# Attention and mixture-of-experts block on one core: scores in two pairs of banks, rows turned by DMA as 16-bit parts, output projections and stores of rows at later steps

## The chip, the cores and the metric

The kernel runs on one core of a Trainium2 chip. The core has a matrix engine (TensorE, PE in the profile; PEld is its loading of weights), a vector engine (DVE), a scalar engine (ACT), GpSimd (POOL) and a queue engine (SP), each with its own instruction stream; they meet only at semaphores. DMA queues move data between the chip's memory (DRAM) and SBUF. TensorE writes to PSUM, which has 8 banks of 512 f32 per partition. The metric is the device time of one launch in microseconds (us).

## The reference

```python
x = x + attn(layernorm(x))        # x: 16 batches x 512 tokens x 256 channels, 16 heads of 16
# attn: qkv = x @ W_attn + b_attn; rotate q, k (angle by head);
#       att = softmax(causal(q k^T / sqrt(16))); y = att v; return y @ W_proj + b_proj
x = x + ffn(layernorm(x))
# ffn: shared SwiGLU(256 -> 512 -> 256) plus the top 2 of 8 experts (same size), chosen by
#      softmax(layernorm(x) @ gate_w.T), weighted by the normalised probabilities
```

All tensors are f32. The kernel makes f32 products out of 16-bit (or fp32r) ones: a value is split in a high and a low part, and high*high + low*high + high*low are summed in PSUM (`products`).

## The kernel before, in words

The program has two halves. The second one (shared expert, routing, experts) begins after the attention and is not touched by the change, apart from the variance that it reads. The first half is attention over 16 batches of 512 tokens. It is a software pipeline written out by hand: `body(b, ...)` is one batch, and has 4 groups of heads (g = 0 to 3) with 5 steps each (s = 0 to 4), so 20 steps. I write a step as (g,s). Every engine runs through the same 20 steps in its own stream, and what stands where is set by a table of steps (`QK = ...`, `PROJ = ...`). The engines wait for each other at semaphores alone, in the order of their streams.

In each step there is a unit of the softmax:

1. `scores`: PE computes the scores of one unit (512 columns for two heads) into the pair of banks `pair_s`, adds the causal mask (L1648, L1668), and DVE takes the row maxima out of PSUM (`row_max`, L1162 to L1168). There is one pair, so scores of the next unit wait for the maxima of this one.
2. Once per group, PE turns the maxima (`maxima`, L1681), ACT writes them out as a 16-bit row (`shift_rows`, L896), and SP copies the row under the q operand (`load_shift`, L454).
3. `shifted`: PE computes the scores transposed with the maximum subtracted into `pair_t` (L1695), ACT takes the exponential (L887), POOL zeroes what lies beyond the diagonal (`select`, L689), and PE multiplies by v (`mix`, L1721) in four pieces.

Before, the row of maxima is made at step 0 of the next group, copied at step 2 and used from step 3 on (`LAG = 8`).

Beside this, for the next batch: load x, normalise its rows (ACT, L841), turn them on PE (`transpose_xn`, L1577), copy the high part (ACT, L850) and the low part (DVE, L1069), then 4 projections to q and k (`project_qk`) and 2 to v (`project_v`), all at L1586 through `products`, with fp32r operands. q and k are split in f16 parts by POOL (L663, L668), stored to DRAM and loaded back as operands (SP, `store_qk` L432, `load_qk` L446: 24 loads a batch).

And for the batch before: the mixed output is turned (`transpose_o`, L1737), divided by the sums (DVE, L1177, L1180), turned again (`transpose_y`, L1745), copied (ACT, L945), projected (`project_out`, L1756, plain f32), added to x (`residual`, L1191), normalised, split and stored (`store_half`, L485). The banks for this side work are `ps_q` (projections of q, k, v and transposes of x), `ps_y` (turned o and y) and `ps_m` (maxima, output projection).

Of the kernel before, what the change touches and what calls it, by code (L numbers as in the profile page):

```python
# [6 lines left out]
F32 = mybir.dt.float32  # L7
F32R = mybir.dt.float32r
# [8 lines left out]
P = 128  # L17
# [26 lines left out]
def build(nc, x, w_attn, b_attn, w_proj, b_proj, ln_scale, ln_bias, gate_w, Wg, Wu, Wd, sWg, sWu, sWd, rope, out):  # L44
# [41 lines left out]
    with ExitStack() as ctx:  # L86
# [9 lines left out]
        def sem(name):  # L96
# [4 lines left out]
        bank = [pair_s[:, 0], pair_s[:, 1], pair_t[:, 0], pair_t[:, 1]]  # L101
        bank += [ctx.enter_context(nc.psum_tensor(f"bank{i}", [P, 512], F32)) for i in range(4, 8)]
        ps_s, ps_t, ps_o, ps_q, ps_m, ps_y = bank[0:2], bank[2:4], bank[4], bank[5], bank[6], bank[7]
# [4 lines left out]
        var_all = sb("var_all", [P, TILES], F32)  # L108
# [30 lines left out]
        wah = sb_a("wah", [P, 2, 3 * C], F32R)  # L139
        wal = sb_a("wal", [P, 2, 3 * C], F32R)  # L140
        wp = sb_a("wp", [P, 2, C], F32)
        bcol = sb_a("bcol", [P, 4], F32)
        qk_max = sb_a("qk_max", [P, 2], F32)
        qk_top = sb_a("qk_top", [P, 2], F32)
        qk_inv = sb_a("qk_inv", [P, 2], F32)
        qk_scale = sb_a("qk_scale", [P, 2], F32)
        exp_scale = sb_a("exp_scale", [P, 1], F32)
        rope_t = early[:, 9 * C:15 * C].rearrange("p (a k n) -> p a k n", a=2, k=3)
# [7 lines left out]
        xh = sb_a("xh", [P, 2, T], F32R)  # L156
        xl = sb_a("xl", [P, 2, T], F32R)
# [12 lines left out]
        y_t = sb_a("y_t", [P, 2, 2, P], F32)  # L170
# [3 lines left out]
        mvb = sb_a("mvb", [P, 2, 2], F32)  # L174
# [4 lines left out]
               for k in range(2)]  # L179
# [69 lines left out]
                 "xn_done shift_done xnT_in xh_done xl_done qk_in qkf_done qkh_done qkl_done v_in v_done "  # L249
                 "s_in max_done m_in m_done mrow_in t_in exp_done sel_done pv_in o_done "  # L250
                 "ot_in y_done yT_in yT_done pr_in x1_done xb_done "
# [12 lines left out]
        x_loaded = [S["x_in0"], S["x_in1"]]  # L264
        x1_stored = [S["x1_out0"], S["x1_out1"]]
# [3 lines left out]
        XN_BANK, QK_BANK, V_BANK = (ps_q, ps_y), (ps_s[0], ps_s[1], ps_o, ps_q), ps_t  # L269
# [6 lines left out]
        LAG, MAXIMA, M_ROWS, M_SP, O_OUT = 8, 0, 1, 2, 3  # L276
        MIX = (0, 2, 2, 3)
        XN_T, XN_HIGH, XN_LOW = ((0, 1), (0, 2)), ((0, 1), (0, 2)), ((0, 1), (0, 3))
        QK, QK_ROWS = ((0, 4), (1, 4), (2, 4), (3, 1)), ((1, 0), (2, 0), (3, 0), (3, 4))
        QK_HIGH, QK_LOW = ((1, 1), (2, 1), (3, 1), (0, 0)), ((1, 2), (2, 2), (3, 3), (0, 1))  # L280
        V_PROJ, V_PROJ_B, VALUES = ((1, 2), (2, 1)), ((1, 3), (2, 1)), ((1, 3), (2, 3))
        QK_STORE, QK_LOAD = ((2, 3), (0, 2)), ((2, 3), (0, 3))
        STATS, VARIANCE, RSTD, SHIFT = ((1, 0), (1, 2)), (1, 4), (1, 4), (2, 1)
        NORMALISE = ((2, 2), (2, 3), (2, 3), (3, 3))
        O_T = ((1, 4), (2, 2), (3, 2), (0, 1))
        DIVIDE = ((2, 1), (2, 2), (3, 2), (0, 2))
        Y_T, Y_OUT = ((2, 3), (0, 3)), ((3, 1), (0, 4))
        PROJ, PROJ_B = ((3, 3), (1, 1)), ((3, 4), (1, 1))
        X_BIAS = ((1, 4), (2, 0), (2, 3), (2, 4))
        X1, X1_STATS, X1_VARIANCE = ((3, 4), (1, 1)), ((0, 0), (1, 2)), ((0, 4), (2, 4))  # L290
        RSTD_B, ROWS = ((0, 4), (3, 0)), ((1, 3), (3, 1))
        HIGH, LOW = ((1, 4), (3, 1)), ((2, 0), (3, 3))
        XRES, ROWS_OUT = (1, 2), ((2, 2), (3, 4))
# [8 lines left out]
        def half_lag(j, *tables):  # L302

            lag, before = head_lag(PROJ_B, j), PROJ_B[j]
# [115 lines left out]
        def _(sp):  # L420
            def load_x(b, par):
                sp.dma_start(x_in[:, par], xv[b]).then_inc(x_loaded[par], 16)

            def store_qk(n, par, j):
# [40 lines left out]
            sp.dma_start(wp[:], w_proj.rearrange("(k p) n -> p k n", p=P)).then_inc(S["const_in"], 16)  # L465
            sp.wait_ge(S["k_filled"], 1)
            for j in range(2):
                store_qk(0, 0, j)
                for third in range(3):
                    for a in range(2):  # L470
                        load_qk(0, 0, j, third, a)
            sp.dma_start(gate_t[:], gate_w).then_inc(S["misc_in"], 16)
# [15 lines left out]

            def body(b, par, cur, prev, prev2, nxt, nxt2):
                if nxt2:  # L490
                    sp.wait_ge(S["xn_done"], b + 1)
                    sp.sem_inc(S["sp_passed"], 1)
                    load_x(b + 2, par)
                for g in range(NG):
                    G = 4 * b + g
                    has1 = (cur or g < 1) and (prev or g >= 1)
                    for s in range(UN):
                        if s == M_SP and has1:
                            load_shift(G - 1, par if g >= 1 else 1 - par, (g - 1) % 4)
                        for j in range(2):  # L500
                            late = QK_LOW[2 * j + 1] < QK[2 * j + 1]
# [7 lines left out]
                        if prev and (g, s) == XRES:  # L509
# [3 lines left out]
                            sp.dma_start(xres[:], xv[b - 1]).then_inc(S["res_in"], 16)  # L513
                        for j, bp in halves_here((g, s), ROWS_OUT, b, prev, prev2):
                            store_half(bp, j)
# [10 lines left out]
            def logit_columns(q):  # L526

                if q == 0:
                    sp.wait_ge(S["xn_done"], NB)
                    sp.wait_ge(S["stats_taken"], NB)  # L530
                elif q == 2:
                    sp.wait_ge(S["xnT_in"], 2 * NB)
# [76 lines left out]
        def _(pool):  # L609
# [16 lines left out]

            pool.wait_ge(S["pool_const"], 2)
            input_rstd(0)

# [26 lines left out]
            input_rstd(1)  # L656

# [13 lines left out]
            def residual_rstd(bp, j):  # L671
                pool.wait_ge(S["varb_done"], 2 * bp + j + 1)
                pool.sem_inc(S["pool_passed"], 1)
                nc.gpsimd.tensor_tensor(rstdb[:], mvb[:, :, 1], neghalf[:, 0:2],
# [1297 lines left out]
```

## Time and profile before

| | |
|---|---|
| median of 3 runs | 1636.59 us (1631.31 to 1638.87) |
| the profiled execution | 1636.21 us, span 1634.5 us |
| PE busy | 1507.8 us (92%) |
| DVE busy | 1045.8 us (64%) |
| POOL busy | 894.7 us (55%) |
| ACT busy | 828.1 us (51%) |
| TensorE clock granted, mean | 0.975 |

The page of the profile cuts the span in 40 slices. The attention takes slices 2 to 18 (up to about 760 us), the slices about 760 to 815 us are its end and the start of the routing, and the rest is the second half, in which PE is busy throughout. In the attention PE, DVE, ACT and POOL all show high shares, so the shares alone do not tell what a batch waits for.

### The profile page before, as it was taken

The page shows a single profiled execution, that of the slowest core. Times are in us where ns is not written, and L with a number is a line of the kernel's source. Part 1 is how long each engine was busy: PE and PEld are TensorE (multiplying, and loading weights), DVE is VectorE, ACT ScalarE, POOL GpSimd, SP SyncE. Part 2 cuts the span into 40 slices and gives each one's busy share as a digit, 9 for nine tenths or more (in the row PEclk, how much of TensorE's full clock was granted, in tenths as well). Part 3 has the DMA queues.
Part 4 walks back from the last instruction along what each step waited for, and adds up shares of the span by engine and source line. Part 5 has one row for each costly group of instructions (what it writes and reads, how often), then busy time and mean ns, then how long its engine had stood idle before and what let it go on. Part 6 is the DMA issues. An engine that isn't in the chain of part 4 may idle for free.

```text
span 1634.5 us, 41525 instructions
## 1 busy us (share of the span) xinstructions
PE 1507.8 (92%) x14714; PEld 1100.9 (67%) x14716; DVE 1045.8 (64%) x1828; ACT 828.1 (51%) x1252; POOL 894.7 (55%) x1121
## 2 busy tenths in 40 slices
PE   3689999999999999987599999999999999999996
PEld 2345555555555555543577888888888898888885
DVE  7567888888888888876468887753333333333332
ACT  1266767666666666655223235544444444444442
POOL 2144555555555555543130777747666666666663
PEclk9699999999999999998699999999999999999998
DMA  2333333333333333334857854446766666766573
GB/s 82 99 92 92 118 99 115 108 105 117 99 105 110 111 105 110 99 116 93 181 155 193 226 124 105 106 105 102 105 104 99 99 101 101 102 99 104 96 104 46
DMA packets 283157, 181.03 MB, mean 111 GB/s; under 512 B 160626, under 2 KB 273650, under 8 KB 282963
## 3 DMA queue, kind: packets, MB, share of 16 engines
q1 hardware_dynamic: 244370, 130.25, 31.7%
q0 software_dynamic: 30016, 35.55, 15.1%
q10 hardware_dynamic: 8576, 12.58, 2.5%
q8 instruction: 129, 2.11, 0.6%
q14 instruction: 66, 0.53, 0.1%
HBM read 83.91 MB, written 60.17 MB: 88 GB/s over the span
## 4 chain that ended last, share of the span: by engine, by line
PE 69%; DVE 10%; DMA 6%; SPq 5%; issue 3%; ACT 3%; POOL 3%; ACTq 0%; POOLq 0%; DVEq 0%
PE bank L1586 21%; PE pair_s L1860 13%; PE bank L1721 7%; PE bank L1860 6%; PE pair_t L1860 6%; PE pair_s L1648 4%; SPq L446 3%; PE pair_t L1695 3%; PE bank L1756 3%; DMA qk_d<-qkl 2%; ACT prob L887 2%; DVE early L1507 1%; PE pair_s L1668 1%; PE bank L1737 1%; DMA k_op<-qk_d 1%
## 5 line engine op out<-in xcount | busy, mean ns | idle before, releaser
L887 ACT ACTIVATE prob<-pair_t 128x1024 f32<-128x1024 f32 x320 | 327.5, 1024 | 230.2 <-PE pair_t L1695 225.1
L689 POOL TENSOR_SCALAR_AFFINE_SELECT prob<-prob 128x256 f32<-128x256 f32 (+1 forms) x448 | 198.1, 456 | 331.1 <-ACT prob L887 323.5
L812 POOL DMA_INDIRECT out_x<-ysb,tok_rows x135 | 216.9, 1607 | 153.6 <-ACT ysb L1023 112.0
L996 ACT CAST early<-early 128x512 f16<-128x512 f32 (+1 forms) x206 | 124.2, 603 | 324.1 <-DVE early L1507 303.9
L1513 DVE TENSOR_TENSOR early<-early 128x512 f16<-128x512 f32 (+1 forms) x206 | 138.9, 674 | 137.9 <-ACT early L996 136.5
L1507 DVE SCALAR_TENSOR_TENSOR early<-pair_s,h_s,sg 128x512 f32<-128x512 f32 (+1 forms) x103 | 75.3, 731 | 224.2 <-PE pair_s L1860 219.3
L1586 PE MATMUL bank<-wbuf,early 128*128 x1620 | 189.0, 273 | 4.5 <-DVE early L1513 3.8
L771 POOL DMA_INDIRECT tok_d<-tok_w,dest_i x128 | 135.1, 1055 | 98.1 <-DVE dest_i L1430 58.1
L1860 PE MATMUL pair_s<-xt,wbuf 128*128 128x256 f16 x1704 | 188.7, 268 | 0.0
L1162 DVE TENSOR_REDUCE mx<-pair_s 128x2 f32<-128x1024 f32 x128 | 156.8, 1225 | 43.6 <-PE pair_s L1668 42.8
L1721 PE MATMUL bank<-prob,v_op 128*32 128x512 f32 (+3 forms) x2048 | 179.4, 445 | 5.0 <-POOL prob L689 4.9
L1586 PEld LDWEIGHTS bank<-wbuf,early 128*128 128x128 f16 x1620 | 157.5, 98 | 24.7 <-issue 5.9
L1860 PEld LDWEIGHTS pair_s<-xt,wbuf 128*128 x1704 | 160.1, 98 | 17.8 <-issue 0.2
L790 POOL DMA_INDIRECT xrow<-xhl_d,tok_rows x135 | 137.6, 1019 | 49.0 <-issue 35.9
L1648 PE MATMUL pair_s<-k_op,q_op 48*128 48x512 f16 (+3 forms) x1024 | 128.4, 309 | 36.2 <-DVE mx L1162 12.8
L1648 PEld LDWEIGHTS pair_s<-k_op,q_op 48*128 48x128 f16 x1024 | 34.8, 94 | 154.8 <-DVE mx L1162 70.9
L1165 DVE TENSOR_REDUCE mx<-pair_s 128x2 f32<-128x768 f32 x128 | 122.0, 953 | 19.5 <-PE pair_s L1668 18.1
L1695 PE MATMUL pair_t<-q_op,k_op 49*128 49x512 f16 (+3 forms) x1024 | 124.1, 299 | 9.3 <-DMA q_op<-m_row 7.4
L988 ACT ACTIVATE sg<-pair_s,silu_s 128x512 f32<-128x512 f32 (+1 forms) x103 | 69.0, 670 | 81.0 <-PE pair_s L1860 67.2
L1860 PE MATMUL bank<-xt,wbuf 128*128 128x256 f16 (+1 forms) x852 | 100.5, 268 | 0.0
L1860 PE MATMUL pair_t<-xt,wbuf 128*128 128x256 f16 (+1 forms) x852 | 100.2, 268 | 0.0
L1507 DVE SCALAR_TENSOR_TENSOR early<-bank,h_s,sg 128x512 f32<-128x512 f32 (+1 forms) x103 | 75.4, 732 | 31.8 <-PE bank L1860 31.5
(272 smaller groups left out, 2738.7 us busy)
## 6 DMA issues: line engine op xcount, KB each, us to landing
q_op<-qk_d SPq DMA_DIRECT2D x192, 64.0 KB, 2.6
k_op<-qk_d SPq DMA_DIRECT2D x192, 64.0 KB, 2.7
x_in<-in_L_attn_x SPq DMA_DIRECT2D x16, 512.0 KB, 4.0
qk_d<-qkh SPq DMA_DIRECT2D x32, 256.0 KB, 2.2
qk_d<-qkl SPq DMA_DIRECT2D x32, 256.0 KB, 2.5
xres<-in_L_attn_x SPq DMA_DIRECT2D x16, 512.0 KB, 4.6
x_d<-x SPq DMA_DIRECT2D x32, 256.0 KB, 2.2
xhl_d<-xhl SPq DMA_DIRECT2D x32, 256.0 KB, 2.5
```

Of the source, the lines that this page charges most:

```text
L689: last = nc.gpsimd.affine_select(out=v, in_=v, compare_op=ALU.is_ge, fill=0.0, base=0, pattern=[[0, v.shape[1]], [1, P]], channel_multipli ...
L790: pool.indirect_dma_start(out=xrow[:, k % GATHERED], out_offset=None, in_=xhl_d, in_offset=bass.IndirectOffsetOnAxis(ap=tok_rows[:, block, ...
L812: pool.indirect_dma_start(out=out, out_offset=bass.IndirectOffsetOnAxis(ap=tok_rows[:, block, 0:1], axis=0), in_=ysb[:, here], in_offset=N ...
L887: nc.scalar.activation(prob[:, half, u].rearrange("p a n -> p (a n)"), pair_t[:].rearrange("p a n -> p (a n)"), ACT.Exp, scale=exp_by).the ...
L1162: last = nc.vector.tensor_reduce(dst[:, :, u, 3], pair_s[:], AX_X, ALU.max)
L1507: nc.vector.scalar_tensor_tensor(out=hb2[:, hh, 0:2 * w], in0=ps_up[hh][:, 0:2 * w], scalar=h_s[:, r:r + 1], in1=sg[:, hh, 0:2 * w], op0=A ...
L1513: nc.vector.tensor_tensor(htl2[:, par, 2 * hh:2 * hh + 2, 0:w], hb2[:, hh, 0:2 * w].rearrange("p (c n) -> p c n", c=2), hth2[:, par, 2 * h ...
L1586: last = nc.tensor.matmul(out, a, m, start=(i == 0), stop=(i == n - 1))
L1648: nc.tensor.matmul(ps_s[a][:, lo:lo + P * (q + 1)], q_op[64 * a:64 * a + KR, par, pair, P * q:P * (q + 1)], k_op[64 * a:64 * a + KR, par, ...
L1695: last = nc.tensor.matmul(ps_t[a][:, lo:lo + n], k_op[rows, par, pair, P * k:P * (k + 1)], q_op[rows, par, pair, P * k:], start=start, sto ...
L1721: last = nc.tensor.matmul(ps_o[32 * h:32 * h + 32, P * k:], v_op[:, vpar, k, GH * gg + h, :], pr[:, unit, h % 2, lo:lo + n], start=(piece ...
L1860: last = nc.tensor.matmul(out[:, w * k:w * k + w], stationary, rows[:, x, 0:w], start=(i == 0), stop=(i == 3 * CC - 1))
```

## The change

In words:

- Scores alternate between two pairs of banks, `pair_s` and the new `pair_u`. A unit waits for the maxima of the unit before last.
- All side work then has one bank left, `ps_a` (bank 7): 4 turned rows of maxima, 4 + 2 projections of q/k and v, 4 turned pieces of o and 2 output projections take turns in it, 16 uses in 20 steps, each behind the read of the one before.
- x after its normalisation and y after its division are no longer turned on PE. POOL splits them in f16 parts (`xn_split`, `y_split`), and SP turns the parts with a DMA transpose from SBUF to SBUF (`xn_columns`: 16 blocks of 128x128 a batch; `y_columns`: twice 8 blocks). The copies L850, L945 (ACT), L1069 (DVE) and the transposes L1577, L1745 (PE) are gone.
- Weights and operands of all projections are f16 pairs. The output projection has 24 products of 256 columns a batch where it had 8 plain f32 ones (16 records in the trace).
- The row of maxima is made at step 1 and used from step 0 of the group after (a lag of 10 units, not 8); the mixing and the copy of o lie up to three groups behind. Output projections lie at (0,2) and (1,0) of the batch after next, where they were at (3,3), (3,4) and (1,1).
- The variance of the residual goes straight to the table that the routing reads (one copy on DVE less).

```diff
-        ps_s, ps_t, ps_o, ps_q, ps_m, ps_y = bank[0:2], bank[2:4], bank[4], bank[5], bank[6], bank[7]
+        bank = [pair_s[:, 0], pair_s[:, 1], pair_t[:, 0], pair_t[:, 1], bank4, pair_u[:, 0], pair_u[:, 1], bank7]
+        pair_of = (pair_s, pair_u)
+        ps_t, ps_o, ps_a = bank[2:4], bank[4], bank[7]
...
-        xh = sb_a("xh", [P, 2, T], F32R)
-        xl = sb_a("xl", [P, 2, T], F32R)
+        xn_hl = sb_a("xn_hl", [P, NT, 2 * C], F16)
+        xn_t = sb_a("xn_t", [P, NT * 2 * CC, P], F16)
...
-        QK, QK_ROWS = ((0, 4), (1, 4), (2, 4), (3, 1)), ((1, 0), (2, 0), (3, 0), (3, 4))
-        QK_STORE, QK_LOAD = ((2, 3), (0, 2)), ((2, 3), (0, 3))
-        PROJ, PROJ_B = ((3, 3), (1, 1)), ((3, 4), (1, 1))
+        QK = QK_ROWS = ((0, 4), (1, 2), (1, 4), (2, 0))
+        QK_STORE = QK_LOAD = ((2, 1), (0, 0))
+        Y_SPLIT, Y_COLUMNS = ((2, 4), (3, 1), (3, 3), (0, 0)), ((3, 2), (0, 3))
+        XN_SPLIT, XN_COLUMNS = ((1, 2), (3, 0), (3, 2), (3, 4)), (0, 0)
+        PROJ = ((0, 2), (1, 0))
...
+            def xn_columns(n):
+                sp.wait_ge(S["xnl_done"], NT * (n + 1))
...
+                sp.dma_start_transpose(xn_t[:], xn_hl[:].rearrange("p t n -> p (t n)")).then_inc(S["xn_cols"], 16)
...
+            def y_columns(bp, j):
+                sp.wait_ge(S["yl_done"], 4 * bp + 2 * j + 2)
...
+                    sp.wait_ge(S["pr_in"], 2 * bp + j)
...
+                sp.dma_start_transpose(y_t[:], y_hl[:, j].rearrange("p t n -> p (t n)")).then_inc(y_turned[j], 16)
...
+            def xn_split(n, t):
...
+                high = xn_hl[:, t, 0:C]
+                nc.gpsimd.tensor_copy(high, xn[:, t]).then_inc(S["xnh_done"], 1)
+                pool.wait_ge(S["xnh_done"], NT * n + t + 1)
+                nc.gpsimd.tensor_tensor(xn_hl[:, t, C:], xn[:, t], high, ALU.subtract).then_inc(S["xnl_done"], 1)
...
-                if some(UN * G + u):
-                    pe.wait_ge(S["max_done"], UN * G + u)
+                if some(UN * G + u - 1):
+                    pe.wait_ge(S["max_done"], UN * G + u - 1)
+                pair_k = pair_of[(UN * G + u) % 2]
...
+            def project_out(bp, j, nxt):
+                pe.wait_ge(y_turned[j], 16 * bp + 16)
...
+                    last = products(ps_a[:, 256 * t:256 * t + 256],
+                                    [((y_t[:, 4 * t + c, :], y_t[:, 4 * t + CC + c, :]), (wp_h[:, c, :], wp_l[:, c, :]))
+                                     for c in range(CC)])
```

The order of the streams shows it at two places. The first is SP at the border of two batches, from the row of maxima at (3,2) on; the names in brackets are the semaphores waited for. Before:

```order
L485 DMA x_d<-x 128x2x256 [waits lo_done]
L486 DMA xhl_d<-xhl 128x2x512
L422 DMA x_in<-in_L_attn_x 128x4x256 [waits xn_done]
L454 DMA q_op<-m_row 1x8x128 [waits m_done]
L454 DMA q_op<-m_row 1x8x128
L432 DMA qk_d<-qkh 128x2x512 [waits qkl_done,ops1]
L432 DMA qk_d<-qkl 128x2x512
L446 DMA q_op<-qk_d 16x4x512 [waits qks1,t_in]
L446 DMA k_op<-qk_d 16x4x512
```

Now, at the same border:

```order
L475 DMA q_op<-m_row 1x8x128 [waits m_done]
L475 DMA q_op<-m_row 1x8x128
L519 DMA_TRANSPOSE y_t<-y_hl 128x8x128 [waits yl_done,pr_in]
L508 DMA x_d<-x 128x2x256 [waits lo_done]
L509 DMA xhl_d<-xhl 128x2x512
L433 DMA x_in<-in_L_attn_x 128x4x256 [waits xn_done]
L453 DMA qk_d<-qkh 128x2x512 [waits qkl_done,ops1]
L453 DMA qk_d<-qkl 128x2x512
L467 DMA q_op<-qk_d 16x4x512 [waits qks1,t_in]
L467 DMA k_op<-qk_d 16x4x512
L443 DMA_TRANSPOSE xn_t<-xn_hl 128x16x128 [waits xnl_done,qk_in,v_in]
```

Two transposes have come in, and the one of x stands behind the store of q and k and the wait for its landing (`qks1`). The second transpose of y follows 8 rows further down.

The second place is PE at steps (0,4) and (1,0), where the first q/k projection and the second output projection stand. Before, (0,4) and the start of (1,0):

```order
L1648 MATMUL pair_s<-k_op,q_op 128x256 [waits max_done]
L1648 MATMUL pair_s<-k_op,q_op 128x256 x3
L1668 MATMUL pair_s<-mask,pick 128x2x64 x4
L1695 MATMUL pair_t<-q_op,k_op 128x512 [waits exp_done]
L1695 MATMUL pair_t<-q_op,k_op 128x512
L1586 MATMUL bank<-xh,wah 128x512 [waits v_done]
L1586 MATMUL bank<-xl,wah 128x512
L1586 MATMUL bank<-xh,wal 128x512
```

Now, from the projection at (0,4) to the output projection at (1,0):

```order
L1640 MATMUL bank<-xn_t,wah 128x512 [waits x1_done,xn_cols]
L1640 MATMUL bank<-xn_t,wah 128x512
L1709 MATMUL pair_u<-k_op,q_op 128x512 [waits max_done]
L1709 MATMUL pair_u<-k_op,q_op 128x512
L1729 MATMUL pair_u<-mask,pick 128x64 x4
L1770 MATMUL pair_t<-q_op,k_op 128x512 [waits exp_done,mrow_in]
L1770 MATMUL pair_t<-q_op,k_op 128x512
L1796 MATMUL bank<-prob,v_op 32x384 [waits sel_done]
L1796 MATMUL bank<-prob,v_op 32x384 x3
L1796 MATMUL bank<-prob,v_op 32x128 [waits sel_done]
L1796 MATMUL bank<-prob,v_op 32x128 x3
L1640 MATMUL bank<-cs,y_t 128x256 [waits qkf_done,y_cols1]
```

PE's stream now holds two waits for DMA transposes close together: `xn_cols` ahead of the first q/k projection and `y_cols1` ahead of the second output projection.

## Rows read from the trace of the kernel before

**Rows 1.** Steady stretch: PE, PEld, DVE, ACT, POOL busy us, clock, DMA share, GB/s

```profile
410.00:460.00 50.00, 48.16 (x495) 26.52 (x494) 43.23 (x83) 34.45 (x48) 26.48 (x47) 1.00 0.36 107
```

**Rows 2.** Chain that ended last, two batches: start us, us, what

```profile
315.78 1.24 DVE mx L1168
...
322.87 0.59 PE bank L1577 x4
323.46 0.33 PE pair_s L1648 x4
323.79 0.11 PE pair_s L1668 x4
323.90 0.22 PE pair_t L1695 x2
324.12 0.57 PE bank L1721 x8
324.69 0.59 PE bank L1745 x4
...
326.01 1.60 PE bank L1586 x6
...
328.21 0.21 PE bank L1681
328.42 0.99 PE bank L1721 x8
...
330.14 1.97 PE bank L1756 x8
...
342.16 1.62 PE bank L1586 x12
344.44 1.00 PE bank L1721 x16
...
404.19 1.24 DVE mx L1168
```

**Rows 3.** Timeline of PE in the second half, f16 products of 256 columns

```profile
828.02 2.78 PE L1586 MATMUL bank<-wsh,early 128*128 128x256 f16 x24
830.63 2.78 PE L1860 MATMUL pair_s<-xrow,wsh 128*128 128x256 f16 x24
```

**Rows 4.** Groups of instructions, 300 to 500 us: busy us, mean ns, idle before

```profile
L887 ACT ACTIVATE prob<-pair_t 128x1024 f32<-128x1024 f32 x91 | 93.1, 1023 | 58.7 <-PE pair_t L1695 57.3
L668 POOL TENSOR_TENSOR qkl<-qkf,qkh 128x512 f16<-128x512 f32 x19 | 22.0, 1159 | 0.0
L716 POOL TENSOR_TENSOR xres<-xres,bpb 128x256 f32<-128x256 f32 x18 | 13.1, 727 | 0.0
L1069 DVE TENSOR_TENSOR xl<-bank,xh 128x512 fp32r<-128x512 f32 x9 | 6.2, 687 | 2.6 <-ACT xh L850 2.6
```

**Rows 5.** Issues of plain DMAs on SP: timeline, and duration ns min/median/max by line

```profile
366.78 0.36 SPq L432 DMA_DIRECT2D qk_d<-qkh  x1
...
369.81 0.32 SPq L446 DMA_DIRECT2D q_op<-qk_d  x1
...
L446 SPq DMA_DIRECT2D k_op<-qk_d x192: 414/426/1729, 38.9 to 733.3; - x192
L454 SPq DMA_DIRECT2D q_op<-m_row x128: 634/640/1488, 60.2 to 764.1; - x128
```

**Rows 6.** DMA transposes by line, of 16, 8 and 4 blocks; issue and landing

```profile
L543 SPq DMA_TRANSPOSE x_in<-xhl_d x4: 1932/2134/3279, 723.7 to 802.9; - x4
...
819.30 1.23 SPq L556 DMA_TRANSPOSE xrow<-xhl_d  x1
...
L586 SPq DMA_TRANSPOSE xt<-xrow x135: 1188/1258/2269, 1077.2 to 1600.6; - x135
...
xrow<-xhl_d SPq DMA_TRANSPOSE x30, 4.2
```

**Rows 7.** Timeline of PE in the first batch, a gap of 5.48 us

```profile
67.06 0.61 PE L1648 MATMUL pair_s<-k_op,q_op 48*128 48x384 f16 x4 [5.48 <-DVE mx L1162]
```

More of the change, by code:

```diff
@@ L656, in _, with y_split @@
             input_rstd(1)
+            for t in range(NT):
+                xn_split(1, t)
+            pool.wait_ge(S["wp_in"], 1)
+            nc.gpsimd.partition_all_reduce(wp_top[:], wp_max[:], P, RMAX).then_inc(S["wp_topped"], 1)
+            def y_split(bp, q):
+                k, j = 4 * bp + q, q // 2
+                pool.wait_ge(S["y_done"], k + 1)
+                if q % 2 == 0 and some(bp):
+                    pool.wait_ge(y_turned[j], 16 * bp)
+                high = y_hl[:, j, q % 2, 0:C]
+                nc.gpsimd.tensor_copy(high, y[:, q % 2]).then_inc(S["yh_done"], 1)
+                pool.wait_ge(S["yh_done"], k + 1)
+                nc.gpsimd.tensor_tensor(y_hl[:, j, q % 2, C:], y[:, q % 2], high, ALU.subtract
+                                        ).then_inc(S["yl_done"], 1)
             def qk_high(n, i):
@@ L721, in body @@
                                 input_rstd(b + 2)
+                            for t in range(NT):
+                                if (g, s) == XN_SPLIT[t]:
+                                    xn_split(b + 2, t)
+                        for q, bp in heads_here((g, s), Y_SPLIT, b, prev, prev2):
+                            y_split(bp, q)
                         for j, bp in halves_here((g, s), RSTD_B, b, prev, prev2):
@@ L868, in prologue @@
                     normalise(0, 0, t)
-                for c in range(2):
-                    xn_high(0, c, XN_BANK[c])
                 act.wait_ge(S["scales_done"], 2)
@@ L1566, in _, with columns @@
         def _(pe):
-            def transpose_xn(n, c, out=None):
-                pe.wait_ge(S["xn_done"], n + 1)
-                if out is None:
-                    out = ps_q
-                    if c:
-                        pe.wait_ge(S["xl_done"], 2 * n + c)
-                    else:
-                        pe.wait_ge(S["qkl_done" if n == 1 else "qkf_done"], 4 * n)
-                for t in range(NT):
-                    last = nc.tensor.transpose(out[:, P * t:P * (t + 1)], xn[:, t, P * c:P * (c + 1)], ident[:])
-                last.then_inc(S["xnT_in"], 1)
+            def columns(part, c):
+                return xn_t[:].rearrange("p (t a c) n -> p a c t n", a=2, c=CC)[:, part, c]
             def products(out, pairs):
@@ L1615, in prologue @@
             def prologue():
-                for c in range(2):
-                    transpose_xn(0, c, XN_BANK[c])
                 pe.wait_ge(S["attn_w"], 2)
@@ L1622, in prologue @@
                     col = 256 * (i % 2) + P * (i // 2)
-                    last = nc.tensor.matmul(ps_m[:, i:i + 1], wa[0:1, 2, col:col + P], one[0:1, :],
+                    last = nc.tensor.matmul(bank[6][:, i:i + 1], wa[0:1, 2, col:col + P], one[0:1, :],
                                             start=True, stop=True)
@@ L1898, in _ @@
             pe.wait_ge(S["gprep"], 4)
+            pe.wait_ge(S["x1_done"], 2 * NB)
             for u in range(SH_UNITS):
```

385 lines of the change are left out of this document (208 added, 177 removed).

## The prediction, made before the changed kernel ran

> **What bounds the kernel now.** I read the page first for the 40 slices: the second half (from about 815 us) is PE at full load and the change leaves it alone, so only the attention counts. Then the chain of waits for the length of a batch: DVE's maximum of the last unit of group 3 stands at 315.78 and, two batches later, at 404.19 [rows 2], so a batch takes 44.2 us. The chain runs mostly on PE, from one product to the next. In a stretch of 50 us PE is busy 48.16, DVE 43.23, ACT 34.45, POOL 26.48 us at the full clock, 2.4 GHz [rows 1]. Per batch that is 42.6 us of PE, 38.2 of DVE, 30.5 of ACT and 23.4 of POOL. PE is the bound, 1.6 us a batch are waits, and DVE is close behind.
>
> **PE: what goes.** The chain gives each piece with its own spacing.
> - Transposes of x: 2 x 0.59 = 1.18 us by L1577 [rows 2]. Those of y: 2 x 0.59 = 1.18 by L1745 [rows 2].
> - q/k projections: 4 groups of 6 products of 512 columns in fp32r, 1.60 each by L1586 x6 [rows 2]. In f16, 24 products of 256 columns take 830.63 - 828.02 = 2.61 us [rows 3], 0.109 each, so 0.218 for 512 columns and 1.31 a group. Saves 4 x 0.29 = 1.16.
> - v projections: 2 x 12 products of 256 columns, 1.62 per 12 by L1586 x12 [rows 2], now 12 x 0.109 = 1.31. Saves 0.62.
> - Output projections: 16 records at 1.97 / 8 by L1756 [rows 2] = 3.94 us, now 24 x 0.109 = 2.61. Saves 1.33.
>
> The sum is 5.5 us, which leaves 37.1 us of PE in a batch. DVE loses the low part of x, 2 x 0.69 by L1069 [rows 4], and one small copy, so it has some 36.5 us. ACT loses four copies and is no bound. With the second pair of banks PE no longer waits for the maxima of the unit just scored. If nothing else came in, a batch would take 37.1 to 38.7 us (with the 1.6 us of waits kept).
>
> **What comes in: the SP queue.** Of the chain through SP I follow one batch from the moment A at which ACT has written the row of maxima of step (3,1), for which SP waits, to the output projection at (1,0). Prices: a plain issue 0.43 + 0.04 between by L446 [rows 5], a row of maxima 2 x 0.64 by L454 [rows 5], a store of q and k up to the first load behind it 369.81 - 366.78 = 3.0 [rows 5]. A DMA transpose of 16 blocks takes 2.13 us of SP, one of 8 blocks 1.23 and lands 4.2 us after its issue [rows 6]. Both are from DRAM. The only transpose from SBUF in the trace has 4 blocks and takes 1.26 by L586 [rows 6]. If the price goes by that row, 8 blocks cost 2.5 and 16 cost 5.0. These are my two ends: below by the row of the same number of blocks, above by the row of the same source.
>
> Low end, in us after A: the first y transpose waits for POOL, which has a selection, a bias (0.73 by L716 [rows 4]) and the two halves of y before it, and goes at 2.0, ends at 3.2. Three plain issues: 4.6. Store of q and k and its wait: 7.6. Two loads: 8.5. Transpose of x: 10.6. Two loads, row of maxima, four loads: 14.8. Second y transpose lands at 19.0. By the high end add 1.3 + 2.9 + 1.3 = 24.5.
>
> When does PE want it? From A to (1,0) PE has nine steps of scores and shifted scores at about 0.63 (0.33 + 0.11 + 0.22 in one, 0.05 less in the other form [rows 2]) = 5.7, mixing 2 x 0.99 + 2 x 1.00 + 0.57, turned maxima 0.21, two transposes of o at 0.59 each (the same form as L1577), one v, one output and one q/k projection at 1.31, so 15.5, less 0.75 because A lies behind PE's own work of its step: 14.8. So PE arrives at 14.8 and the transpose at 19.0 at the earliest. PE waits, and the length of a batch is now set by a ring: 19.0 on SP, then PE's other 37.1 - 14.8 = 22.3 us up to the next A.
> - Low: 19.0 + 22.3 = 41.3.
> - High: 24.5 + 22.3 + 1.6 of waits = 48.4.
> - Halfway: 21.7 + 22.3 + 1.6 = 45.6.
>
> I take 42.0: the low end, because the rows with the same number of blocks are the nearest to the instruction that is added, and 0.7 us for waits at the one shared bank, less than today's 1.6 since DVE's maxima ended most of those. That the transpose of x is late too (it lands at 8.5 + 5 = 13.5, PE wants it at 11.8) lies inside the ring: PE's wait there shortens the next one.
>
> The Trainium skill (Advanced Engine Details and Errata, "X-Bar Transpose (TRN2)") says that transpose DMAs on this chip are as fast as regular ones. The trace disagrees as to SP's own time: a plain 64 KB load holds it for 0.43 us, a transpose of 16 blocks for 2.13 [rows 5, 6]. By that rule alone the chain would be 3.3 us shorter and the ring about 38 us, near the first rival.
>
> **POOL** gets eight pairs of a copy and a subtraction of 256 columns. Half of the 512-column subtraction (1159 ns by L668 [rows 4]) is 0.6, the 256-column f32 one takes 0.73 by L716 [rows 4]. A pair is 0.9 to 1.2 us, so 7.2 to 9.6 a batch: 31 to 33 us of 42. It fits, but six of the eight pairs lie in the last two groups, where POOL has over 9 us of work in about 10. Selections now have a step or more before their mixing, so I charge nothing; its price is the third rival.
>
> **Ends of the pipeline.** In the first batch PE stands for 5.5 us because DVE waits for a load of x [rows 7]. The statistics move from (1,0) to (0,1), so this wait now meets the pipeline five units earlier, and the load lies behind one more transpose: +3 to +10, I take +8. The last batch, which has no projections for a next one, loses its waits: -6 (0 to -9). The end of the attention has two more units of exponentials (2 x 1.02 + handover by L887 [rows 4]) and turns y by DMA: 0 to +10, I take +4. One batch near the start has no y: -2. Together +4. The steady batches are 13.
>
> **Sum.** 13 x (42.0 - 44.2) = -28.6, and +4: 1636.2 - 24.6 = 1611.6 us. The profiled execution (1636.21 us) stands 0.4 us from the median of the runs shown (1636.59), so I predict 1612 us. Its own range, with the ring at 40.7 to 43.2: 1595 to 1627.
>
> **Rivals.**
> 1. The queue does not bind (17%). SP is ahead of PE, because a row or two of the chain goes faster than its price. For it: SP is idle much of a batch now. Against it: even the low end comes 4 us after PE. Then PE bounds with 37.1 + 1.6 = 38.7: 13 x -5.5 + 4 = -67.5, 1569 us.
> 2. The queue binds harder, and the kernel is slower (35%). One mechanism: the transpose from SBUF holds SP by the price of the 4-block row, so the second y transpose lands near 21.7 to 24.5 after A, and PE stands at (1,0), ahead of all scores behind it. It decides from a landing of 20.2 on, where ring and today's batch are equal (20.2 + 22.3 + 1.6 = 44.1). Halfway: 13 x 1.4 + 4 = +22, 1658 us. At the top: 13 x 4.2 + 4 = +59, 1695 us. For it: the only row of this source has 1.26 us for 4 blocks. Against: that row may be mostly a fixed price.
> 3. POOL becomes the bound of groups 1 to 3 (8%): selections come late and mixing waits about 2 us a batch more than in the forecast. 44 us a batch: 13 x -0.2 + 4, 1638 us.
>
> **Chances.** Forecast 40%, rivals 17, 35 and 8%. A difference of 0.5%, 8 us, is about what a measurement can tell from none. Of the forecast 35 points are faster and 5 the same; rival 1 is all faster; of rival 2, 31 points are slower and 4 the same; of rival 3, 5 the same and 3 slower. Faster 52%, same 14%, slower 34%. The range runs from under rival 1 to above the middle of rival 2: 1565 to 1672 us.
>
> **What the profile after would show.** PE: no transposes of x and y, 24 products of 0.11 us spacing for the output projection, about 37 us of PE work a batch. SP: transposes of 16 blocks at 2.1 us right, at 4 us or more rival 2. PE's waits: the longest ones should be for the second y transpose and the x transpose, 2 to 4 us each batch; none of them there is rival 1. Waits for DVE's maxima should be nearly gone. Waits for POOL's selections over 2 us a batch would be rival 3. The prediction is wrong if a steady batch takes under 40 or over 44 us, or if the wait at (1,0) is not for the DMA.

## The result, and the profile after

The changed kernel takes 1682.74 us (median of 4 runs, 1681.82 to 1684.85), the kernel before 1636.96 us beside it: ratio 1.0275, 95% interval 1.0254 to 1.0295. It is slower by 46 us. Predicted were 1612 us in a range of 1565 to 1672: the sign was wrong and the time lies outside the range.

The same stretch of 50 us as in [rows 1], for the kernel after (PE, PEld, DVE, ACT, POOL busy us, clock, DMA share, GB/s), and below it twelve whole batches:

```profile
410.00:460.00 50.00, 44.30 (x460) 19.68 (x458) 40.35 (x75) 31.73 (x44) 35.35 (x65) 0.93 0.47 128
196.39:762.21 565.82, 486.92 (x5136) 221.86 (x5136) 450.02 (x807) 338.44 (x453) 385.85 (x705) 0.94 0.46 123
```

No engine is full any more: PE falls from 48.2 to 44.3 us of 50, and its clock is no longer always granted in full. A batch takes 565.82 / 12 = 47.15 us instead of 44.15. The chain of waits in one of these batches, which answers to [rows 2]:

```profile
432.44 1.27 SPq L519
...
433.83 0.50 SPq L508
434.38 0.47 SPq L509
...
434.96 0.43 SPq L433
...
435.59 0.46 SPq L453
...
436.10 4.52 DMA qk_d<-qkl
...
440.78 0.32 SPq L467
...
441.76 2.84 SPq L443
...
449.66 3.31 DMA y_t<-y_hl
453.02 1.50 PE bank L1640 x12
```

In [rows 2] the chain steps from one product to the next. Here it leaves PE for 20 us and runs down SP's queue (its stream of DMA issues and waits, worked off in their order): first y transpose (L519), two stores of rows, load of input rows (L433), second store of q and k (L453), its landing, first load (L467), x transpose (L443), more loads, second y transpose, output projection. What PE did meanwhile, by its timeline:

```profile
442.59 0.38 PE L1770 MATMUL pair_t<-q_op,k_op 49*128 49x256 f16 x4
447.18 1.03 PE L1640 MATMUL bank<-xn_t,wah 128*128 128x512 f16 x2 [4.20 <-DMA xn_t<-xn_hl]
...
453.02 1.48 PE L1640 MATMUL bank<-cs,y_t 128*128 128x256 f16 x12 [0.17 <-DMA y_t<-y_hl]
```

PE stands for 4.20 us because the x transpose hasn't landed; the projection behind it starts slowly (1.03 us for two products, 0.60 elsewhere: the lower clock, 1.2 GHz, granted 0.50), and then the second y transpose is only just there. Over the stretch from 196 to 762 us, by the waits:

```profile
PE bank L1640 <- DMA xn_t<-xn_hl: 52.6, 12, 5.2
...
PE bank L1640 <- DMA y_t<-y_hl: 9.1, 11, 2.4
...
PE pair_s L1709 <- DVE mx L1228: 1.6, 2, 1.1
```

Waits for the two transposes: 61.7 us in twelve batches. The waits of PE's scores for maxima, which the second pair of banks was to take away, are 1.6 us. In twelve batches of the kernel before there were only 2.4 us of them, and all of PE's idle time was 529.76 - 512.62 = 17.1 us:

```profile
182.40:712.16 529.76, 512.62 (x5234) 280.32 (x5232) 453.29 (x855) 360.15 (x500) 291.21 (x517) 1.00 0.36 108
...
PE pair_s L1648 <- DVE mx L1166: 2.4, 12, 0.2
```

The transposes' own time on SP (ns min/median/max), which answers to [rows 6]:

```profile
L443 SPq DMA_TRANSPOSE xn_t<-xn_hl x16: 1885/1928/2842, 23.6 to 724.0; - x16
...
L519 SPq DMA_TRANSPOSE y_t<-y_hl x32: 1231/1266/2586, 149.2 to 845.1; - x32
```

So at the median they hold SP about as long as transposes of 16 and 8 blocks from DRAM (2.13 and 1.24 us), not what the 4-block row from SBUF suggested.

Batch by batch, from the maximum of the last unit of group 3 to the next one (before | after): end of the first batch 94.0 | 111.9 us; second batch 43.8 | 39.2; third 44.6 | 45.3; twelve steady ones 44.15 | 47.15 each; last 48.3 | 40.4. The sum is +17.9 - 4.6 + 0.7 + 36.0 - 7.8 = +42.2 us, and 3.4 more come by the end of the span. The first batch, by the timelines of DVE and then of POOL, POOL's two rows without a wait for anything that the profile shows:

```profile
59.03 0.15 DVE L1199 TENSOR_SCALAR wp_top<-wp_top 128x1 f32<-128x1 f32 x1 [8.04 <-POOL wp_top L711]
...
72.61 0.75 DVE L1098 BATCH_NORM_STATS2 st<-x_in 128x6 f32<-128x256 f32 x2 [8.97 <-DMA x_in<-in_L_attn_x]
...
89.30 1.12 DVE L1114 SCALAR_TENSOR_TENSOR shift<-mv,rstd 128x4 f32<-128x4 f32 x1 [7.65 <-POOL rstd L661]
...
58.62 0.38 POOL L711 PARTITION_ALL_REDUCE wp_top<-wp_max  x1 [6.06 <-issue]
...
88.21 1.05 POOL L661 TENSOR_TENSOR rstd<-mv,neghalf 128x4 f32<-128x4 f32 x1 [8.70 <-issue]
```

### The profile page after: what moved, and what is told of

It is laid out like the page before. It is cut to its first block, busy times and chain, and to the rows that moved or that the text cites. A ratio compares the mean times of both kernels' runs of the same rounds, so it can differ in the third digit from the quotient of the medians.

```text
span 1680.1 us, 41545 instructions
## 1 busy us (share of the span) xinstructions
PE 1467.5 (87%) x14588; PEld 1019.8 (61%) x14588; DVE 1042.9 (62%) x1774; ACT 798.6 (48%) x1189; POOL 1027.9 (61%) x1378
## 4 chain that ended last, share of the span: by engine, by line
PE 51%; SPq 13%; DMA 10%; DVE 9%; POOL 7%; issue 6%; ACT 4%; ACTq 0%; POOLq 0%; DVEq 0%
PE pair_s L1927 13%; PE bank L1640 12%; PE pair_u L1640 7%; PE bank L1927 6%; PE pair_t L1927 6%; SPq L467 6%; DMA qk_d<-qkl 5%; DMA y_t<-y_hl 3%; PE bank L1796 2%; POOL prob L756 2%; SPq L475 2%; SPq L443 2%; ACT prob L948 1%; SPq L519 1%; PE pair_t L1770 1%
## 5 line engine op out<-in xcount | busy, mean ns | idle before, releaser
L1796 PE MATMUL bank<-prob,v_op 128*32 128x512 f32 (+3 forms) x2048 | 185.3, 458 | 0.0
L1640 PE MATMUL bank<-xn_t,wah 128*128 128x512 f16 x248 | 88.4, 444 | 56.9 <-DMA xn_t<-xn_hl 56.9
L1224 DVE TENSOR_REDUCE mx<-pair_u 128x2 f32<-128x1024 f32 x64 | 78.1, 1221 | 62.6 <-PE pair_u L1729 62.6
L1640 PE MATMUL bank<-wbuf,early 128*128 x852 | 104.8, 273 | 4.6 <-DVE early L1576 3.8
L918 ACT ACTIVATE qkf<-bank,bcol 128x512 f32<-128x512 f32 x60 | 41.2, 686 | 125.1 <-PE bank L1640 124.7
L1640 PE MATMUL pair_u<-wbuf,early 128*128 x768 | 94.3, 273 | 0.0
L1640 PEld LDWEIGHTS bank<-wbuf,early 128*128 128x128 f16 x852 | 82.6, 98 | 15.5 <-issue 5.8
```

Source lines behind the costliest of these rows:

```text
L1640: last = nc.tensor.matmul(out, a, m, start=(i == 0), stop=(i == n - 1))
L1796: last = nc.tensor.matmul(ps_o[32 * h:32 * h + 32, P * k:], v_op[:, vpar, k, GH * gg + h, :], pr[:, unit, h % 2, lo:lo + n], start=(piece ...
```

## Experiments

There are two questions: what stretches a steady batch by 3.0 us, and what makes the first batch 17.9 us longer. Theory 1: SP's queue is the ring, and the place of the transposes in it decides. Rivals: POOL's backlog, late loads, the price of turning, the lower clock. Ratios are to the kernel before, with 95% intervals. Each experiment changes the kernel after unless it says otherwise.

**1. The x transpose ahead of the first load, and later.** Both are moves in SP's order alone.

```diff
 # a: directly behind the second store of q and k, ahead of the loads
+if j == 1 and nxt and prev and (g, s) == XN_COLUMNS: xn_columns(b + 1)
...
-if nxt and prev and (g, s) == XN_COLUMNS: xn_columns(b + 1)      # its old place, behind the first loads
 # b: two steps later
-XN_COLUMNS = (0, 0)
+XN_COLUMNS = (0, 2)
```

> Only SyncE's order is changed against the changed kernel: the turning of the normalised input (x transpose) is issued right behind the second store of q and k, ahead of the first load of q and k, which waits for that store to land (5.2 us in the trace). Theory 1 (SyncE's queue decides where the x transpose lands): the halves are ready at 437.6 and the transpose is issued there instead of at 441.76, so PE's idle time of 4.2 us a batch in front of the q projection goes, and with it the stretch at the lower clock behind it, up to 2.7 us; the period falls from 47.15 to between 40.5 and 43.5 us, the time to 1590 to 1635. Theory 2 (GpSimd's backlog decides): the halves of y and x come out of GpSimd late, and a transpose issued earlier gains at most the difference of one wait; time within 10 us of 1682. Theory 3 (loads of q and k, now behind the transpose, become late): the idle time moves to the scores, 1670 to 1690.

> The x transpose is issued two steps later in SyncE's order, behind four more loads of q and k and one pair of maxima rows (three load pairs' worth of 0.9 us less the one already ahead, and 1.4). Theory 1: each microsecond of delay in the queue is a microsecond of the period, so the period grows by 3 to 4 us and the time by 14 to 16 times that: 1725 to 1745. Theories 2 and 3: no change, within 5 us of 1682.

Measured: a 1664.56 us (1.0162, 1.0132 to 1.0192), b 1711.76 us (1.0456, 1.0426 to 1.0486). Batches of 46.06 and 49.20 us instead of 47.15. Both signs are as theory 1 says, both sizes are smaller than expected: -1.1 us a batch, where 3.6 to 6.6 were expected, and +2.05, where 3 to 4 were. PE's waits from 196 to 762 us, first a, then b:

```profile
PE bank L1640 <- DMA y_t<-y_hl: 35.6, 12, 4.0
...
PE bank L1640 <- DMA xn_t<-xn_hl: 14.2, 11, 2.1
```

```profile
PE bank L1640 <- DMA xn_t<-xn_hl: 90.7, 12, 8.6
```

In a the wait for x goes down by 38 us and the one for y up by 26: the second y transpose comes last on the same queue, and it is issued only 2.1 us earlier than without the edit (counted from the row of maxima of step (3,1), in the mean of twelve batches). The wait changes its name, not its cause. In b all of it is x's. So what must come earlier is the end of the queue's work, not one transpose. Theory 2 (no change) is out. Of theory 3 there is this much in a: PE never waits for loads of q and k, but 5.1 us for the row of maxima behind the x transpose, for which it doesn't wait in the kernel after.

**2. The landing of the store.** The second store of q and k parts is put at other places.

```diff
-if there and (g, s) == QK_STORE[j]: store_qk(n, npar, j)
+if there and (g, s) == QK_STORE[j] and j == 0: store_qk(n, npar, j)
+if j == 1 and nxt and (g, s) == (3, 0): store_qk(b + 1, 1 - par, 1)    # c
+if j == 1 and nxt and (g, s) == (3, 4): store_qk(b + 1, 1 - par, 1)    # i: ahead of rows and x_in
```

> The second store of q and k parts is issued at step (3,0) instead of (0,0) of the next batch, the loads and the x transpose stay where they are in the order. The store has long landed when the first load asks for it. Theory 1: the wait of 4 us goes from SyncE's queue, the x transpose is issued at about 438, and the period falls as with the transpose issued first: 40.5 to 43.5 us, time 1590 to 1635. Theory 2: within 10 us of 1682. If it is the transposes' own issue time on SyncE (1.9 and 1.3 us) that binds, it falls by 2 us a batch at most: 1650.

> The changed kernel with the second store of q and k parts issued at step (3,4) directly ahead of the store of rows (512 KB) and the load of input rows (512 KB) instead of behind them. Theory L (the landing of 5.2 us, against 3.0 us in the kernel before, comes from these two transfers and the y transpose being ahead of it on the DMA queue): the store is issued 1.6 us earlier and lands within 3 to 3.6 us of its issue, so that the first load comes about 3 us earlier; the period falls by 2.5 to 3.5 us, the time to 1635 to 1650. Rival (the landing is as long wherever the store stands, from the load on the DMA engines as a whole): 1.6 us a batch, 1657 to 1662.

Measured: c 1634.84 us (0.9983, 0.9966 to 1.0001), i 1648.24 us (1.0077, 1.0050 to 1.0104), batches of 44.47 and 44.46 us. In i, SP's timeline:

```profile
417.81 0.43 SPq L453 DMA_DIRECT2D qk_d<-qkh  x1
418.29 0.47 SPq L453 DMA_DIRECT2D qk_d<-qkl  x1
418.88 0.43 SPq L508 DMA_DIRECT2D x_d<-x  x1
419.35 0.50 SPq L509 DMA_DIRECT2D xhl_d<-xhl  x1
419.97 0.64 SPq L433 DMA_DIRECT2D x_in<-in_L_attn_x  x1
421.00 0.43 SPq L467 DMA_DIRECT2D q_op<-qk_d  x1
```

From the store's first issue to the first load are 3.2 us (417.81 to 421.00), against 5.2 in the kernel after (435.59 to 440.78) and 3.0 in [rows 5]. In the mean of the twelve steady batches it is 3.5 against 5.7 us, and 3.7 (3.0 to 4.8) in the kernel before, so [rows 5] shows a short one. The store is the same, and the y transpose still stands ahead of it; only the row stores and the load of input rows (1 MB) now stand behind it. So a landing depends on what is ahead of it on the queue, and theory L holds. Part of the gain goes back: the x transpose holds SP for 3.0 us at the median in i and in c, where it was 1.93.

In c, SP hardly waits for the landing of this store any more, but the batch is no shorter than in i (44.47 us, where 40.5 to 43.5 were expected). PE's waits from 196 to 762 us:

```profile
PE bank L1642 <- DMA y_t<-y_hl: 29.3, 11, 4.3
PE pair_s L1711 <- DVE mx L1230: 9.1, 10, 1.8
...
PE bank L1642 <- DMA xn_t<-xn_hl: 4.9, 5, 1.3
```

The second y transpose, behind eight loads, is again the last.

**3. The whole queue in order.** The store as in c, the loads three steps later, the second y transpose one step earlier.

```diff
-QK_STORE = QK_LOAD = ((2, 1), (0, 0))
+QK_STORE, QK_LOAD = ((2, 1), (0, 0)), ((2, 1), (0, 3))       # and the store's edit c
-Y_COLUMNS = ((3, 2), (0, 3))
+Y_COLUMNS = ((3, 2), (0, 2))
```

> Against the changed kernel only SyncE's order: the second store of q and k parts at step (3,0), its loads three steps later (from (0,3)), so that the x transpose stands directly behind the load of input rows, and the second y transpose one step earlier, behind the maxima row and ahead of the loads. Theory 1 (the place of the two transposes in SyncE's queue is all that stretches the period): PE's waits for both transposes, still 29 us for y and 5 us for x over twelve batches with the early store alone, and the lower clock behind them go; a batch in which that kernel ran at the full clock took 42.6 us with 2.5 us of such waits, so the period is 40 to 41.5 us and the time 1585 to 1605. Rival (another ring, over GpSimd's backlog or VectorE's maxima, takes over at once): within 8 us of 1635.

Measured: 1596.72 us (0.9758, 0.9731 to 0.9784), a batch of 40.99 us. Twelve batches of it:

```profile
186.29:678.14 491.85, 460.86 (x5136) 216.76 (x5136) 448.57 (x807) 338.80 (x453) 383.82 (x705) 1.00 0.53 142
...
PE bank L1642 <- DMA xn_t<-xn_hl: 1.6, 2, 0.8
```

The clock is full. In these twelve batches PE's waits for the x transpose are 1.6 us, and the waits list none for y. No instruction of PE, DVE, ACT or POOL was changed. This is the experiment that settles the cause: the 3.0 us that a steady batch lost, and 3.2 more that it should have gained, were SP's order.

The ring (the work that has to pass once a batch through SP's queue and then through PE) can be measured in each kernel: the time from SP's issue of the row of maxima of step (3,1) to the start of the output projection behind the second y transpose, in the mean of the twelve steady batches, and the rest of the batch up to the next such row.

| kernel | to the projection | rest | batch |
|---|---|---|---|
| b, x transpose later | 25.0 | 24.2 | 49.20 |
| after | 22.9 | 24.3 | 47.15 |
| k, filled wait (experiment 5) | 22.4 | 25.1 | 47.50 |
| a, x transpose first | 20.8 | 25.2 | 46.06 |
| h, plain copies (experiment 4) | 20.2 | 24.3 | 44.48 |
| i, store ahead | 20.1 | 24.3 | 44.46 |
| c, store early | 17.9 | 26.6 | 44.47 |
| whole queue in order | 15.2 | 25.8 | 40.99 |

In b, after, h and i the rest is the same within 0.1 us: there the batch follows the queue one for one. In a and k 0.9 and 0.8 us of what is won in the queue are lost in the rest. From i to c 2.2 us are won in the queue and none in the batch; what fills the rest there no run separates.

**4. The price of turning.** Plain copies of the same bytes; the turning is left out, so what follows works on other data.

```diff
-sp.dma_start_transpose(xn_t[:], xn_hl[:].rearrange("p t n -> p (t n)"))...
+sp.dma_start(xn_t[:].rearrange("p b n -> p (b n)"), xn_hl[:].rearrange("p t n -> p (t n)"))...   # y_t the same
```

> The changed kernel with plain copies of the same bytes between the same buffers in place of the transposes of x and y: the turning is left out, so what is computed behind them is other data. Price theory (turning makes the queue slow): issue on SyncE falls from 1.9 to 2.8 us to about 0.5 for x and from 1.27 to about 0.5 twice for y, the landing of 4.3 to 5.9 us for x by 1 to 2 us; the waits in front of the q projection and the output projections shrink by 2.5 to 4 us a batch, and the time falls to 1625 to 1650. Place theory (only where they stand in the queue counts): the wait behind the second store is untouched, the issue times give 1 to 2 us a batch at most, 1655 to 1670.

Measured: 1643.43 us (1.0028, 1.0008 to 1.0048), a batch of 44.48 us. Size and time to landing by the table of DMA issues, and then SP's timeline:

```profile
xn_t<-xn_hl SPq DMA_DIRECT2D x16, 512.0 KB, 3.5
...
y_t<-y_hl SPq DMA_DIRECT2D x32, 256.0 KB, 2.7
```

```profile
416.84 0.55 SPq L453 DMA_DIRECT2D qk_d<-qkh  x1
...
422.07 0.32 SPq L467 DMA_DIRECT2D q_op<-qk_d  x1
...
424.01 0.52 SPq L443 DMA_DIRECT2D xn_t<-xn_hl  x1
```

Turning costs 2.7 us a batch while the queue binds, as the price theory said: 1.4 us of SP for x, 0.7 for each y, and part of the landings. But the first load still comes 5.2 us after the store's first issue (5.7 in the mean of twelve batches), so its long landing doesn't come from turning. PE still waits 44.9 us for the copies from 196 to 762 us, and the kernel is still not faster than before. Price and place are both real; place is worth more (6.2 us) and costs nothing to put right.

**5. The lower clock.** PE works through its wait.

```diff
...                                   # from the fourth batch on
-pe.wait_ge(S["xn_cols"], 16 * n + 16)
 pe.wait_ge(S["x1_done"], 2 * (n - 3) + 1)
+for _ in range(14): nc.tensor.matmul(ps_a[:], wah[:, 0, 0:P], wal[:, 0, 0:512], start=True, stop=True)
+pe.wait_ge(S["xn_cols"], 16 * n + 16)
```

> The changed kernel, in which TensorE does 14 further f16 products of 512 columns in front of its wait for the x transpose from the fourth batch on, between the weights' high and low halves, into the bank that the q projection overwrites right after; nothing reads their result. At 0.218 us each at 2.4 GHz they take 3.05 us of an idle time that is 4.2 to 5.2 us in every steady batch, so they delay nothing. Theory K (what follows the idle time runs at the lower clock because TensorE stood, which costs 2.2 us a batch: TensorE is busy 486.9 us in twelve batches of the changed kernel at a mean granted clock of 0.94, against 460.9 us for the same 5136 groups of records at 1.00 in the kernel with the queue reordered): the clock stays up and 1.5 to 2.2 us of a batch go, 20 to 30 us in all: 1653 to 1663. Rival (the lower clock falls into TensorE's waits for the second y transpose, which comes when SyncE's queue lets it, so that it costs nothing): within 5 us of 1682.

Measured: 1688.10 us (1.0312, 1.0292 to 1.0332), a batch of 47.50 us; 5 us slower, not 20 to 30 faster. PE's timeline:

```profile
445.39 3.20 PE L1651 MATMUL bank<-wal,wah 128*128 128x512 f16 x14
450.61 0.60 PE L1640 MATMUL bank<-xn_t,wah 128*128 128x512 f16 x2 [2.02 <-DMA xn_t<-xn_hl]
...
452.60 1.07 PE L1800 MATMUL bank<-prob,v_op 128*32 128x384 f32 x16
456.04 2.74 PE L1640 MATMUL bank<-cs,y_t 128*128 128x256 f16 x12 [2.36 <-DMA y_t<-y_hl]
```

The filler did keep the clock up for the q projection (0.60 us instead of 1.03), and PE then waited 2.36 us for the second y transpose, where the clock fell instead. My theory K is refuted: PE's busy time of 486.9 against 460.9 us looks like 2.2 us a batch of loss, but here the slow work stood in front of a wait that took its place. From 196 to 762 us the wait for x fell from 52.6 to 11.5 us and the one for y rose from 9.1 to 29.4.

**6. The first batch.** One reduction across partitions for all weights (e), and the third batch's input rows loaded earlier (d); each alone, and both on top of the ordered queue of experiment 3.

```diff
 # e
+nc.vector.tensor_reduce(qk_max[:, 3:4], wp[:], XY, ALU.max, apply_absolute_value=True)   # ahead of the reduction of q, k, v
...
-nc.gpsimd.partition_all_reduce(wp_top[:], wp_max[:], P, RMAX).then_inc(S["wp_topped"], 1)
 # d
+load_x(2, 0)
 xn_columns(1)
...
```

> The largest weight of the output projection is reduced across partitions together with those of q, k and v, so that GpSimd has one reduction across partitions instead of two. The trace shows 6.06 us ahead of the second reduction and 8.70 us ahead of the power that follows it in which GpSimd waits for nothing. Theory A (these gaps are GpSimd's change between two kinds of operation, and they cost the first batch): the 8.70 gap and VectorE's wait of 7.65 us at 89.3 go, the other one lies beside the wait for the input rows (VectorE until 72.6) and gives nothing: 1672 to 1677. Theory B (the first batch is bound by the late load of input rows alone): within 2 us of 1682.

> The changed kernel with only the third batch's input rows issued earlier, ahead of the second x transpose and the shared weights' loads. VectorE's wait for these rows (9.0 us at 72.6) falls to nothing, but it lies in front of the wait for the power on GpSimd at 88.2, which comes 8.7 us after the reduction's neighbour on its queue is asked for. Theory B2: the first batch ends 5 to 9 us earlier, 1674 to 1678. Rival: the end of the batch is set by GpSimd's late power alone and nothing changes, within 3 us of 1682.

> The kernel before this one with two edits in the first batch: one reduction across partitions instead of two, and the load of the third batch's input rows issued ahead of the second x transpose and the loads of the shared weights. The first batch ends 10 us earlier by the first edit, as measured alone. Theory B2 (the 9 us that VectorE waits for these rows are a second loss of the first batch): 5 to 9 us more, so 15 to 19 us below the kernel with the queue alone. Rival (the rows' wait lies beside another): 10 us below.

Measured: e 1672.15 us (1.0204, 1.0173 to 1.0236), d 1672.30 us (1.0203, 1.0184 to 1.0222), both with the queue 1581.69 us (0.9651, 0.9630 to 0.9673), which is 15.0 us below the queue alone. The first batch ends at 101.97, 102.81 and 94.26 us instead of 111.91 (109.22 with the queue alone). With both it ends where that of the kernel before ends (94.02), though its first scores still come 7 us later (53.7 against 46.6).

The last 5.6 us of idle time in the prologue, ahead of the remaining reduction, I tried to hide by reducing first:

```diff
-for t in range(NT): xn_split(0, t)
...
 nc.gpsimd.partition_all_reduce(qk_top[:], qk_max[:], P, RMAX)
+for t in range(NT): xn_split(0, t)
```

> The kernel with the queue reordered and both edits of the first batch, and in the prologue GpSimd reduces across partitions ahead of the halves of the first batch's normalised input instead of behind them. If the 5.63 us in which GpSimd waits for nothing ahead of the reduction are its change to that kind of operation, they fall beside the wait for the weights' maxima (22.96) as in the kernel before; the reduction runs at about 24 instead of 29.2, the halves end at about 29, the first products start at 33 instead of 35.6: 2.5 to 5.5 us off 1581.7. Rival: the halves, now later, make the first transpose late by as much, no change within 1 us.

Measured: 1584.17 us (0.9673, 0.9646 to 0.9699), no gain. POOL:

```profile
23.23 0.39 POOL L683 PARTITION_ALL_REDUCE qk_top<-qk_max  x1 [7.32 <-DVE qk_max L1163]
23.51 0.46 POOL L676 CAST xn_hl<-xn 128x256 f16<-128x256 f32 x1
31.20 0.66 POOL L678 TENSOR_TENSOR xn_hl<-xn,xn_hl 128x256 f16<-128x256 f32 x1 [7.23 <-issue]
```

The reduction did come 6 us earlier, but the subtraction behind it now stands for 7.23 us. The idle time goes with the change between the reduction and the two-operand operations: it stands ahead of a reduction that follows them (5.6 to 6.1 us) and ahead of the first of them behind a reduction (7.2 to 8.8). The copy at 23.51, right behind the reduction, passes without it.

**7. One pair of banks**, on top of the kernel of 1581.69 us.

```diff
-pair_of = (pair_s, pair_u)
+pair_of = (pair_s, pair_s)          # and the wait: max_done of the unit before, not of the one before that
```

> The same with one part of the change undone: all scores go to one pair of banks, and TensorE waits for the maxima of the unit before. Theory P (the second pair is worth something once the queue doesn't bind): in 20 units a batch TensorE waits for VectorE between 0.3 and 0.6 us at the most of them, so the period is 3 to 7 us longer: 45 to 110 us on the time. Rival (TensorE's other work between two units covers the maxima of 1.2 us anyway): within 10 us of the kernel with two pairs.

Measured: 1635.00 us (0.9984, 0.9972 to 0.9996), 53.3 us more, a batch of 43.77 instead of 41.15 us. PE's waits for maxima come up:

```profile
PE pair_s L1706 <- DVE mx L1225: 31.7, 65, 1.3
...
PE pair_s L1706 <- DVE mx L1221: 23.0, 62, 0.5
```

So in the new order of work the second pair is worth 2.6 us of a steady batch and 9.5 us of the first, once the queue lets it. The kernel before, with one pair and its own order, had hardly any such waits (2.4 us in twelve batches): the 2.6 us are not a gain over it. What the pair is worth in the kernel after, where PE waits for the queue, no run shows.

## Why the prediction was wrong

- **What bounds the kernel before**: right. But it put most of the 1.6 us of waits a batch down to DVE's maxima, and the waits of PE list only 2.4 us for them in twelve batches, of 17.1 us of idle time.
- **PE: what goes.** It said 5.5 us a batch, to 37.1. With full clock PE is busy 460.86 / 12 = 38.4 us against 512.62 / 12 = 42.7 of the kernel before: 4.3 us. Six products of 512 columns take 1.40 us, not 1.31, and twelve of the output projection 1.42. Mis-sized by 1.2 us.
- **The SP queue, its price.** I took the low end, the row with the same number of blocks: 2.13 and 1.23 us on SP; measured 1.93 and 1.27 at the median. Right. Rival 2 gave the outcome (queue binds, slower; 1682.7 lies between its 1658 and 1695) by a mechanism that isn't there, so by luck: it needed transposes from SBUF at the 4-block price.
- **The step that failed is the chain of the queue from A to the second y transpose, and in it the landing of the store.** Predicted, and measured in the mean of the twelve steady batches, in us after A (taken as SP's issue of that row of maxima): first y transpose 2.0, 2.0; store behind three issues 4.6, 5.3; first load 7.6, 11.0; x transpose off SP 10.6, 14.2; second y transpose issued 14.8, 19.5; output projection 19.0, 22.9. So the chain was 3.9 us too short. The largest term is the store's landing: I took 3.0 us from [rows 5], a store with nothing large issued in the 6 us ahead of it, for one with a y transpose and 1 MB just in front; here it took 5.7, and experiment 2 brings it to 3.5 by moving that megabyte alone. The issues and the short pieces of 0.05 us between issues and waits add 1.9 us more than priced, and the second y transpose lands 0.8 us sooner.
- **"That the transpose of x is late too lies inside the ring"**: right, and experiments 1 and 5 show it: what x's wait gives up, y's takes.
- **PE's other 22.3 us**: 47.15 - 22.9 = 24.3, which is 1.3 us above the 22.3 and the 0.7 of waits allowed. Some of it is the mis-sized PE work (1.2 us in the whole batch). How the remainder divides between that, the lower clock behind y's wait and the single shared bank no run separates.
- **Rival 1** (no bound by the queue, 38.7 us a batch, 1569 us) is nearest to what the reordered kernel does, at 41.0 us a batch and not 38.7: DVE is busy 448.57 / 12 = 37.4 us of it and PE 38.4, so neither alone fills it.
- **Rival 3**, POOL: from 300 to 500 us the weight loads of mixing wait 1.0 us for selections, and PE itself has no such wait in the list. Out.
- **Ends of the pipeline.** First batch +8 predicted, +17.9 measured. The late load of x was seen, the second reduction across partitions was charged nothing: on POOL it adds an idle 6.06 us in front and 8.70 behind. Second batch -2 predicted, -4.6 measured. Last batch -6 predicted, -7.8 measured; end of the attention +4, measured +3.4.
- **The sum**: -28.6 for 13 steady batches and +4 was predicted; +36.0 for 12 and +9.6 for the rest was measured.

## What to carry to other kernels

An in-order issue queue is a resource with a period of its own: write down what stands in it, and put what an engine is waiting for (here the two transposes) ahead of loads that are needed ten steps later, and a store well ahead of the wait for its landing. The queue need not be full for that: here it stood idle in its wait for the landing. When one wait is removed and another of the same queue appears in its place, the queue's length is the cause, not the item; move the last item, not the one with the longest wait. Time the landing of a transfer by rows with the same traffic ahead of it, and by all of them: the one row that I took was among the shortest of 3.0 to 4.8 us.

## What the runs showed of the hardware

- The load that waits for the second store of q and k parts (2 x 256 KB) goes 5.7 us after the store's first issue (mean of twelve batches, 5.1 to 7.2) when a transpose, 512 KB of row stores and a 512 KB load were issued in the 3.3 us ahead of it. With the row stores and the load behind the store, and the transpose still ahead, it is 3.5 us (3.2 to 4.9); with a plain copy in place of the transpose it stays at 5.7.
- A DMA transpose from SBUF holds SP about as long as one from DRAM: 1.93 us for 16 blocks against 2.13, 1.27 for 8 against 1.24. In its place a plain copy of the same bytes takes 0.52 to 0.54. The time of 16 blocks is not fixed: up to 2.84 us in the kernel after, 3.0 at the median and up to 4.6 in i and c, 2.0 and up to 3.3 with the whole queue in order.
- POOL stands 5.6 to 6.1 us ahead of a reduction across partitions that follows two-operand operations, and 7.2 to 8.8 us ahead of the first two-operand operation behind one, with nothing waited for; in the kernel before once (38.25 us, behind one), in the kernel after twice each. The Trainium skill (GPSIMD Engine Reference, "Instruction dispatch") says that the first call of a freshly loaded kernel pays about 6 us for loading its code, with no instruction in the profile. The rows ahead of the reduction agree with it in size; those behind it are 1 to 3 us longer, and no run here shows whether code is loaded there.
- After PE had stood for 4.20, 2.43 and 2.36 us its next products ran at 1.2 GHz (two of 512 columns in 1.03 us, twelve of 256 in 2.72 and 2.74, against 0.60 and 1.42; the granted clock of these stretches is 0.50). Behind 14 filler products and 2.02 us of standing they ran at 2.4 GHz (0.60, granted clock 1.00). In experiment 5 the full clock ahead of the next wait gained nothing (47.50 us a batch against 47.15).
